# Gate products of a convolution block: from block-diagonal matmuls to matmuls of 64 rows per frequency

## What was changed

Each pair's product with a 128-column block-diagonal `gates` block for Wg and one for Wi (256 columns in all) becomes two products, one for each frequency: 64 rows, and 64 columns of Wg with 64 of Wi. The two of a pair follow one another, on rows 0 to 63 and on rows 64 to 127. The even frequencies' results lie in one bank, the odd ones' in the other; the rank-one products, the sigmoid and the multiplication read and write in that order.

```diff
         def gate_bank(g, m):
-            w = min(P, C * freqs_of(g))
-            banks = ps[0:TK, 4 + 2 * (g % 2):6 + 2 * (g % 2), :].rearrange("p b (i m c) -> p (b i) m c", i=2, m=2)
-            return banks[:, 0:pairs_of(g), m, 0:w]
-        def by_pair(a, g):
-            return a.rearrange("p (n w) -> p n w", n=pairs_of(g))
+            banks = ps[0:TK, 4 + 2 * (g % 2):6 + 2 * (g % 2), :].rearrange("p h (i m c) -> p h i m c", i=GP, m=2)
+            return banks[:, 0:halves_of(g), 0:pairs_of(g), m, :]
+        def halves_of(g):
+            return freqs_of(g) // pairs_of(g)
+        def by_half(a, g):
+            return a.rearrange("p (i h c) -> p h i c", i=pairs_of(g), h=halves_of(g))
...
                     for i in range(pairs_of(k)):
-                        o = ps[0:TK, 4 + 2 * (k % 2) + i // 2, 2 * P * (i % 2):2 * P * (i % 2) + 2 * P]
                         at = GP * (k % GSLOTS) + i
                         high = gates[:, GH + at:WIH + 1:WIH - GH - at, :]
                         low = gates[:, GL + at:WIL + 1:WIL - GL - at, :]
-                        pe.matmul(o, x1h[:, k % 2, i, :], high, start=(i % 2 == 0), stop=False, skip_group_check=True)
-                        pe.matmul(o, x1h[:, k % 2, i, :], low, start=False, stop=False, skip_group_check=True)
-                        ins = pe.matmul(o, x1l[:, k % 2, i, :], high, start=False, stop=False,
-                                        skip_group_check=True)
+                        for x, w, first in ((x1h, high, i == 0), (x1h, low, False), (x1l, high, False)):
+                            for h in range(halves_of(k)):
+                                r = slice(C * h, C * h + C)
+                                ins = pe.matmul(ps[0:TK, 4 + 2 * (k % 2) + h, P * i:P * i + P], x[r, k % 2, i, :],
+                                                w[r, :, r], start=first, stop=False, skip_group_check=True)
...
                 def rank_one(k):
-                    for i in range(0, pairs_of(k), 2):
-                        n = min(2, pairs_of(k) - i)
-                        o = ps[0:TK, 4 + 2 * (k % 2) + i // 2, :].rearrange("p (i m c) -> p i m c", i=2, m=2)
-                        at = GP * P * (k // 4) + P * i
-                        pe.matmul(o[:, 0:n, 0, :], Lt[:, k % 4, :], Rg[:, at:at + P * n],
+                    n = pairs_of(k)
+                    at = GP * P * (k // 4)
+                    g_rows = Rg[:, at:at + P * n].rearrange("p (i h c) -> p i h c", i=n, h=2)
+                    w_rows = Rw[:, 0:P * n].rearrange("p (i h c) -> p i h c", i=n, h=2)
+                    for h in range(halves_of(k)):
+                        o = ps[0:TK, 4 + 2 * (k % 2) + h, :].rearrange("p (i m c) -> p i m c", i=GP, m=2)
+                        pe.matmul(o[:, 0:n, 0, :], Lt[:, k % 4, :], g_rows[:, :, h, :],
                                   start=False, stop=False, skip_group_check=True)
-                        ins = pe.matmul(o[:, 0:n, 1, :], Lt[:, 0, :], Rw[:, 0:P * n],
+                        ins = pe.matmul(o[:, 0:n, 1, :], Lt[:, 0, :], w_rows[:, :, h, :],
                                         start=False, stop=True, skip_group_check=True)
```

More of the change, by code:

```diff
@@ L653, in gate_of @@
                         act.wait_ge(gated_ready, NG * j + q - 1)
-                    act.activation(by_pair(gate[0:TK, q % 2, 0:w], q), gate_bank(q, 0), ACT.Sigmoid,
+                    act.activation(by_half(gate[0:TK, q % 2, 0:w], q), gate_bank(q, 0), ACT.Sigmoid,
                                    scale=rstd[0:TK, 0:1]).then_inc(gate_ready, 1)
@@ L1257, in chunk @@
                     dve.wait_ge(gate_ready, NG * j + g + 1)
-                    dve.tensor_tensor(by_pair(xf[0:TK, 2 * GP * C * g:2 * GP * C * g + w], g), gate_bank(g, 1),
-                                      by_pair(gate[0:TK, g % 2, 0:w], g), mul).then_inc(gated_ready, 1)
+                    dve.tensor_tensor(by_half(xf[0:TK, 2 * GP * C * g:2 * GP * C * g + w], g), gate_bank(g, 1),
+                                      by_half(gate[0:TK, g % 2, 0:w], g), mul).then_inc(gated_ready, 1)
                     if 1 <= g < NG - 1:
```

## The program it belongs to

```python
b, c, f, t = x.shape                      # 8, 64, 161, 400
u = x.transpose(0, 3, 1, 2).reshape(b * t, c, f)
y = _s4d(u, ...)                          # along the 64 channels, then Wout over the frequencies, GLU
x = y.reshape(b, t, c, f).transpose(0, 2, 3, 1) + x
g = sigmoid(_conv2d(_layernorm(x, w0, b0), Wg, bg, 0))   # Wg: 64 x 64 over the channels, each frequency
x = _conv2d(x, Wi, bi, 0)                                # Wi: 64 x 64 over the channels, each frequency
y = _conv2d(_layernorm(x * g, w1, b1), Wc, bc, 1)
return y
```

## The kernel as it stood

| | |
|---|---|
| time, median of three | 745.99 us |
| the profiled execution: span of its slowest core | 743.5 us; the time of an execution beside it: 745.96 to 746.94 us |
| spans of the eight cores | 739.2 to 743.5 us |
| mean granted clock of TensorE | 0.954 to 0.958 |
| TensorE matmul / weight load busy | 84% / 81% of the span |
| VectorE / ScalarE / GpSimd busy | 64% / 59% / 58% |

### Profiler output for the unedited kernel

One profiled execution on the slowest core, in us unless ns is written; L12 is line 12 of the kernel. 1 busy time (PEld: TensorE's weight loads), 2 busy tenths in 40 slices (PEclk: granted clock), 3 DMA queues, 4 the chain that ended last, 5 costly groups with the idle time before them and its releaser, 6 DMA issues.

```text
span 743.5 us, 13541 instructions; the slowest of 8 cores (739.2 to 743.5 us)
## 1 busy us (share of the span) xinstructions
PE 627.3 (84%) x4744; PEld 599.4 (81%) x4744; DVE 476.4 (64%) x1010; ACT 438.5 (59%) x972; POOL 430.7 (58%) x484
## 2 busy tenths in 40 slices
PE   1068698999896699999896799999896799799698
PEld 1028598899886699999886799999886799799697
DVE  6992266668763357768773367768773367768766
ACT  2025566678763366678763466678763466368543
POOL 9421289656373279746372379746373389646355
PEclk9999999999998999999998999999998999899889
DMA  8629600100254520000154620000154600000023
GB/s 208 174 44 165 170 1 1 45 1 2 78 150 145 181 75 1 24 23 1 56 159 137 195 82 2 23 23 2 57 160 134 200 2 1 2 1 1 1 88 136
DMA packets 30532, 54.91 MB, mean 74 GB/s; under 512 B 13820, under 2 KB 24726, under 8 KB 29110
## 3 DMA queue, kind: packets, MB, share of 16 engines
q1 hardware_dynamic: 30130, 53.54, 25.1%
q0 software_dynamic: 336, 0.51, 0.4%
HBM read 37.11 MB, written 16.93 MB: 73 GB/s over the span
## 4 chain that ended last, share of the span: by engine, by line
PE 60%; DMA 15%; DVE 12%; POOL 5%; issue 3%; SPq 2%; ACT 2%; DVEq 0%; POOLq 0%
DMA out_dram<-turn 12%; PE ps L919 8%; PE ps L845 6%; PE ps L846 5%; PE ps L847 5%; PE ps L807 4%; PE ps L812 4%; PE ps L808 4%; PE ps L809 4%; PE ps L830 4%; POOL x L518 4%; PE ps L770 3%; DMA x<-in_xt_dram 3%; PE ps L793 3%; PE ps L894 2%
## 5 line engine op out<-in xcount | busy, mean ns | idle before, releaser
L518 POOL TENSOR_TENSOR x<-x,turn 100x322 f32<-100x322 f32 x128 | 159.0, 1264 | 28.7 <-DVE turn L1200 20.2
L498 POOL TENSOR_TENSOR gates<-G,gates 64x256 fp32r<-64x256 f32 x168 | 119.8, 713 | 84.5 <-ACT gates L596 77.7
L544 POOL TENSOR_TENSOR parts<-turn,parts 128x400 fp32r<-128x400 f32 (+1 forms) x84 | 85.9, 1025 | 102.5 <-ACT parts L685 101.7
L1200 DVE TENSOR_TENSOR turn<-ps,turn 100x322 f32<-100x322 f32 x128 | 63.1, 494 | 71.8 <-ACT turn L605 65.9
L919 PE MATMUL ps<-parts,Wself_h 128*128 128x400 f32 x168 | 67.9, 404 | 38.8 <-DVE turn L1298 37.8
L685 ACT ACTIVATE parts<-turn 128x400 fp32r<-128x400 f32 (+1 forms) x84 | 44.1, 525 | 92.8 <-DVE turn L1285 92.4
L845 PE MATMUL ps<-gates,parts 128*100 128x256 f32 x324 | 96.2, 297 | 2.9 <-DVE parts L1218 1.6
L605 ACT ACTIVATE turn<-ps 100x322 f32<-100x322 f32 x128 | 56.2, 440 | 70.9 <-PE ps L812 70.5
L846 PE MATMUL ps<-gates,parts 128*100 128x256 f32 x324 | 91.8, 283 | 0.0
L847 PE MATMUL ps<-gates,parts 128*100 128x256 f32 x324 | 91.6, 283 | 0.0
L807 PE MATMUL ps<-Wh,parts 128*100 128x322 f32 x256 | 85.2, 333 | 1.1 <-DVE turn L1200 0.9
(11 more groups left out here) (144 smaller groups left out, 1616.6 us busy)
## 6 DMA issues: line engine op xcount, KB each, us to landing
out_dram<-turn SPq DMA_DIRECT2D x80, 200.0 KB, 2.4
xring<-in_xc_dram SPq DMA_DIRECT2D x20, 400.0 KB, 3.7
x<-in_xt_dram SPq DMA_DIRECT2D x3, 1800.0 KB
xring<-in_xc_dram SPq DMA_DIRECT2D x7, 600.0 KB, 5.6
x<-in_xt_dram SPq DMA_DIRECT2D x3, 1200.0 KB
x<-in_xt_dram SPq DMA_DIRECT2D x3, 800.0 KB
x<-in_xt_dram SPq DMA_DIRECT2D x1, 2200.0 KB
x<-in_xt_dram SPq DMA_DIRECT2D x1, 1825.0 KB
```

The costliest lines, as they stand in the source:

```text
L498: pool.tensor_tensor(gates[r, GL + at:GL + at + n, r], G[r, GP * g:GP * g + n, :], gates[r, GH + at:GH + at + n, r].bitcast(F32), ALU.subt ...
L518: pool.tensor_tensor(dst, dst, glu[s % 2][0:TK].rearrange("p c f -> p f c"), ALU.add).then_inc(residual_added, 1)
L544: pool.tensor_tensor(vl[:, g % VSLOTS, 0:n, :], vw[:, g % 2, 0:n, :], vh[:, g % VSLOTS, 0:n, :].bitcast(F32), ALU.subtract).then_inc(v_low ...
```

## Forecast, written ahead of the run

TensorE was taken to set the gating stage's pace, with ScalarE the bound after the change. A group falling from 2.23 to some 2.05 us saves 0.2 us, 16 us over about 20 groups of four chunks: 730 us, range 721 to 793.

## On the chip

Change in run time: +2.8%.

| | before | after |
|---|---|---|
| time, median | 745.99 us | 767.52 us |
| all executions | 745.78 to 746.94 us (5) | 766.26, 767.12, 767.52, 769.42, 800.69 us |
| spans of the eight cores, profiled execution | 739.2 to 743.5 us | 731.8 to 764.4 us |
| mean granted clock by core | 0.954 to 0.958 | 0.900 to 0.953 |
| matmul instructions | 4744 | 5704 |

The changed kernel is slower: 1.0281 of the time before, with a 95% interval from 1.0262 to 1.0301, and each of its five executions is slower than any of before. An execution in which the cores of one die run longer at a lower clock is otherwise left out as disturbed; here a lower clock on some cores is the change's own effect, so all five are listed, while the ratio rests on those of 767.12 and 767.52 us alone.

A forecast was written before the change was run, and what follows sets the result against it.

The forecast's parts named there:

- The step that failed: the clock: Gating stage: pace read in a 20 us window at granted clock 1.00, gain applied to about 20 groups of four chunks.
- Halves that overlap: Gate products: the array's two halves can work at the same time, each streaming half the columns.
- The prediction's main case: Gate products: halves overlap in their loads too, so 24 matmuls take 12 x 0.08 = 1.0 us; faster 0.5.
- The estimate of 0.08 us for a load: Gate products: load of 100 columns, estimated from the 0.06 us a short matmul waits for its weights.
- ScalarE as the next bound at 2.05 us a group: Gating stage: TensorE needs about 1.85 us a group, ScalarE 1.9 us becomes the bound, some 2.05 us with hand-overs.
- the group's other eight matmuls: Gating group: four transposes and four rank-one products besides the twelve products, some 0.8 us.
- The time at full clock: Whole kernel: 0.2 us less for each of about 20 groups of four chunks, 16 us, so 730 us.
- The strongest way to the other side: Gate products: the halves' weight loads go one after the other, 1.9 us for 1.42, giving 786 us; slower 0.42.

## Looking back

### Why the prediction was wrong

The prediction said 730 us, in a range from 721 to 793; 767.52 us was measured, 2.8% slower and not 2.1% faster.

**The step that failed: the clock.** The prediction took the gating stage's pace from 20 us in the second chunk, "at a granted clock of 1.00", and multiplied the gain by four chunks. In the last chunk there is no work of a next chunk to fill TensorE's waits ahead of the stage, and there the clock had fallen to 0.50 already before the change; the row of the granted clock by slices has a dip there. With block-diagonal matmuls of 128 rows and 256 columns it was back within about 7 us. With those of 64 rows and 128 columns it stayed at 0.50 through the stage on five of eight cores in the profiled execution, with TensorE busy all the time from 652 to 716 us. A group takes 3.88 us there (products begin at 649.39 and 653.27 us on core 1) and 2.16 on a core at full clock; 1.72 us more for some 17 groups make 29 us, and the spans of a core that stayed down and of one that recovered differ by 764.4 - 733.9 = 30.5 us. This is the main cause of the outcome, and it was shown four ways. With the old products in the last chunk alone the kernel took 739.9 us; with the new ones in the last chunk alone 774.6 us; with 16 small matmuls in the waits ahead of that stage, which kept the clock at 1.00, 733.0 us; and with the last chunk's products on all 128 rows, as many and as short, all eight clocks came back, after some 20 us, and the kernel took 756.7 us. The Trainium skill's page "TensorE: Matmul & The Clock Gate", in its section "What's actually happening", says that the throttled state is the default and that activity releases it; the trace agrees for matmuls of 128 rows, and it shows that a TensorE without a gap is not enough: here 64 us without one, at 0.50.

**Halves that overlap: right, and mis-sized.** The prediction's main case was that the two halves also overlap in their loads, at 12 x 0.08 = 1.0 us for 24 products. They took 1.20 us, 0.050 each. With the even frequencies' twelve first and the odd ones' after them, nothing else changed, they took 1.97 us, 0.082 each, so it is the turn of the halves that pays: 0.77 us a group. The estimate of 0.08 us for a load came from a wait of 0.06 us read in the last stage; there the matmul of 400 columns takes 0.19 us (387.50 to 387.69) and not 0.18, so that the wait is 0.05. The same page, in its section "The mechanism", says that a weight load overlaps matmuls in flight only where their row groups differ. The 0.050 against 0.082 us agrees that it overlaps where they differ; the "only" does not hold here. Before the change matmuls of 256 columns, each with a load ahead of it, all on the same 128 rows, started 0.118 us apart, no more than 256 columns take at the pace of those of 400 (0.19 x 256 / 400 = 0.12 us), which leaves no time for a load that does not overlap.

**ScalarE as the next bound at 2.05 us a group: not reached, and the gain of a group was half of the forecast.** The prediction took 2.23 us down to 2.05. By the starts it is 2.27 down to 2.16 us, 0.11 in place of 0.2, and TensorE has no idle time in it. The products took 0.2 us more than estimated, and the group's other eight matmuls, for which the prediction kept 0.8 us, took 0.95. From the first rank-one product to the transposes it is 0.48 us in place of 0.43, and from the transposes to the products 0.44 or 0.52 in place of 0.30 or 0.44. Two of the runs separate this: with the last chunk's products on all 128 rows the two steps take 0.43 and 0.29 us, and with products of 64 rows, one half after the other, 0.48 and 0.44; a group takes 2.87 and 2.88 us there, and VectorE's result, for which the products wait, is ready some 0.7 us ahead of them. So going from 128 rows to 64 costs some 0.15 us a group and coming back 0.05. The Trainium skill's page "TensorEngine Tiling (Array Packing)", under "Key Properties", says that a change of tiling mode drains TensorE; the two steps agree. The prediction had no term for them: 0.2 us for each of 80 groups, as much as the whole gain that it forecast.

**The time at full clock: close, and partly by luck.** Cores that recovered took 731.8 to 733.9 us, against 739.2 to 743.5 before. With the clock kept up ahead of the last gating stage the kernel takes 733.0 us; the same 16 matmuls in the old kernel give 745.95 us, so that the halving is worth 13 us, where 16 were forecast. Not all of it is the gain of the groups: each gating stage at full clock got 2.5 us shorter (45.6 us of products in place of 48.1 in the second chunk), 10 us in four chunks. The rest lies outside these stages; the slowest core of the one kernel against the slowest of the other is part of it, as the median cores of the two profiled executions are 11 us apart.

**The strongest way to the other side: not the one that came.** The prediction saw serial weight loads, 786 us, at 0.08 us a product. That price was right (0.082 us with the halves one after the other), its condition did not hold. The range thus reached 767 us by luck, for a reason that was not there, and "slower" had 0.42 for the same wrong reason.

**What stays open.** The overlap of two neighbours is not what keeps the clock down: with the halves one after the other it fell too, and stayed at 0.50 for the rest of the stage, while the run with all 128 rows, which has no overlap either, brought it back on all eight cores. That leaves the rows without work, as far as these two runs go, which differ in the order of the products besides. It is not the whole account. Short matmuls have a part in it, since with full rows and 128 columns each clock was down for some 20 us, and with 256 columns for 3 to 7 us, before the change and with the old products in the last chunk alone. And three cores of the changed kernel came back after some 10 us, sooner than with full rows and 128 columns. What decides on which cores it returns is open; in the five executions of the changed kernel they were different ones. With the halves one after the other the clock fell in the last chunk although it had been kept up to the stage's beginning, and it stayed at 1.00 in the second chunk with the same products; the reason is open. Nor is a late return the new form's alone, it seems: in one of seven executions of the kernel before, at 754.96 us, two cores took 751.6 and 752.6 us at a mean clock of 0.92, and no trace shows where.

### What to carry to other kernels

Read the granted clock at the entry of every stage that a change touches, not in the middle of one: where it falls in the kernel before, ask what brings it back, and whether the new form still does. Matmuls on half of the rows are worth issuing in turn on the two halves (0.050 in place of 0.082 us each here), and a stage of them should be entered at full clock: a few matmuls into an unused bank, in time in which TensorE waits anyway, took the changed kernel here from 767.5 to 733.0 us. Where cores of one execution fall into two groups of spans on both dies, compare the clock by windows on one core of each before anything else. And a form that changes how many rows are at work should be charged for each change, here 0.2 us for going and coming back.

### What the runs showed of the hardware that was not expected

- The granted clock stayed at 0.50 for some 90 us (core 1, 640 to 730 us), 64 of them without a gap in TensorE's work, on 64-row matmuls in turn with transposes and rank-one products; entered at 1.00, the same sequence kept 1.00 for the whole stage on all eight cores.
- Behind a gating stage of 64-row products at full clock, in the first three chunks, the clock fell to 0.50 for some 3.5 us at 10 of 24 stage ends (core 1 of the changed kernel: 0.52 from 359.5 to 363 us, after a wait of 1.0 us). With the products of before it fell at none of 24 (core 2: 1.00 from 364.5 to 368 us, after a wait of 1.1 us).
- At half clock the 24 products take 2.19 us (649.39 to 651.58), 0.091 each; at full clock 1.20 us, 0.050 each. With the halves one after the other they take 3.59 and 1.97 us.
- Going from matmuls of 128 rows to matmuls of 64 and back costs some 0.15 and 0.05 us at full clock.
- A matmul of 128 rows and 128 columns costs 0.090 us where one of 256 columns costs 0.118: cutting the columns alone saves a quarter of its time. On 64 rows it costs 0.082, and only in turn with matmuls on the other half 0.050.
